# One scanned state for both channel halves, turned on TensorE and summed over states on VectorE

### Which function is being tuned?

```python
def step(h, inp):                       # the selective scan, per sequence
    dA_t, dBx_t, C_t = inp
    h = dA_t * h + dBx_t                # [b, 256 channels, 16 states]
    y = jnp.einsum('bdn,bn->bd', h, C_t)
    return (h, y)
# dA = exp(dt * A), dBx = dt * B * xs; B and C: 16 values for each token
y = ys.transpose(1, 0, 2) + xs * D
y = y * jax.nn.silu(res)
out = y @ W_out
...
# the block
h = _layernorm(x) * (1 + ca) + sa
x = x + ga * mamba(h)                   # 16 sequences, 256 tokens, 128 wide
h = _layernorm(x) * (1 + cb) + sb
x = x + gb * attention(h)               # 16 heads of 64, values and output through the top 2 of 8 experts
```

### Which lines change?

A chunk becomes one state for both halves of the channels (256 channels, 512 tokens). B is multiplied on VectorE as before, with B broadcast over the halves. After the scan, TensorE turns the scanned state with eight 128 x 128 transposes into two PSUM banks, so that tokens lie on the partitions, and VectorE adds each turned 128 x 256 block, times C as a scalar for each token, to an accumulator in SBUF: four operations a chunk. The C values are turned once a pair, and so is the accumulated sum, back to channels on partitions. The C rows are not loaded by DMA any more.

```diff
@@ -68,7 +68,7 @@
             return Signal(ctx.enter_context(nc.semaphore("s_" + name)), per)
 
 
-        bc_dram = nc.dram_tensor("bc_rows", [NP, 2 * NS, TP], F32).ap()
+        b_dram = nc.dram_tensor("b_rows", [NP, NS, TP], F32).ap()
         x1_dram = nc.dram_tensor("x1_rows", [NP, P, NT, DM], F32).ap()
         p_dram = nc.dram_tensor("proj_rows", [NP, P, NT * NE * DH], F32).ap()
         v_dram = nc.dram_tensor("mixed_rows", [NP, 2, P, 32, DH], F32).ap()
@@ -123,7 +123,8 @@
         dA = sb("dA", [P, 2, 2, 2, L])
         bx = sb("bx", [P, 3, 2, TP])
         Bb = sb("Bb", [P, 2, 2, TP])
-        Cb = sb("Cb", [P, 2, 2, TP])
+        CT = sb("CT", [P, NT, 2 * NS])
+        acc = sb("acc", [P, NT, DI])
         xb = sb("xb", [P, NT, DM])
         ga = sb("ga", [P, 2, DM])
         x1 = sb("x1", [P, NT, DM])
@@ -186,7 +187,7 @@
         def bank(name):
             return ctx.enter_context(nc.psum_tensor(name, [P, 512], F32))
 
-        Y = [bank("Y0"), bank("Y1")]
+        T = [bank("T0"), bank("T1")]
         S = [bank("S0"), bank("S1")]
         Q, PT, O, X = bank("Q"), bank("PT"), bank("O"), bank("X")
 
@@ -203,8 +204,9 @@
 
         s_dt, s_dtx, s_y0, s_sr2 = sig("dt"), sig("dtx"), sig("y0", 2), sig("sr2")
         s_bb = [sig("bb0", 64), sig("bb1", 64)]
-        s_cb = [sig("cb0", 64), sig("cb1", 64)]
-        s_dA, s_bm, s_scan, s_cm, s_nr = sig("dA", NCH), sig("bm", NCH), sig("scan", NCH), sig("cm", NCH), sig("nr", NCH)
+        s_dA, s_bm, s_scan, s_hst, s_acc = (sig("dA", NCH), sig("bm", NCH), sig("scan", NCH), sig("hst", 2 * NCH),
+                                            sig("acc", NT * NCH))
+        s_ctp, s_ct, s_yt = sig("ctp"), sig("ct"), sig("yt", 2)
 
         s_xb, s_ga, s_y1, s_y2, s_po, s_t1, s_x1, s_x1w = (sig("xb", 16), sig("ga", 16), sig("y1", 2), sig("y2"), sig("po"),
                                                            sig("t1"), sig("x1"), sig("x1w", 16))
@@ -304,8 +306,8 @@
         for c in range(NCH):
             t = 2.5 + (13 * c) // 8
             plan(t, ("M1", "chunk", c), vector=t + 1.5)
-            plan(t + 2.5, ("M1", "times_c", c))
-            plan(t + 4.5 if c < NCH - 1 else 31.0, ("M1", "sum", c))
+            plan(t + 2.0, ("M1", "flip", c))
+            plan(t + 3.0, ("M1", "acc", c))
         for e in ENGINES:
             PLAN[e].sort(key=lambda entry: entry[0])
 
@@ -361,20 +363,17 @@
                     sp.dma_start(xa[:, :, :], x_pairs[k]).then_inc(s_xa.sem, 16)
                 elif (stage, name) == ("M0", "xdbl"):
                     sp.wait_ge(s_xds.sem, s_xds.at(k, 1))
-                    sp.dma_start(bc_dram[k], xdbl[RK:RK + 2 * NS, :]).then_inc(s_bcw.sem, 16)
+                    sp.dma_start(b_dram[k], xdbl[RK:RK + NS, :]).then_inc(s_bcw.sem, 16)
                 elif (stage, name) == ("M1", "chunk"):
                     if a[0] % 2 == 0:
                         g = a[0] // 2
-                        rows = bc_dram[k, 2 * g:2 * g + 2, :]
+                        rows = b_dram[k, 2 * g:2 * g + 2, :]
                         if g == 0:
 
                             sp.wait_ge(s_dtx.sem, s_dtx.at(k, 1))
                         else:
                             sp.wait_ge(s_bm.sem, s_bm.at(k, 2 * (g - 1)))
                         sp.dma_start(Bb[:, g % 2], grow(rows, 0, P)).then_inc(s_bb[g % 2].sem, 16)
-                        rows = bc_dram[k, NS + 2 * g:NS + 2 * g + 2, :]
-                        sp.wait_ge(s_cm.sem, s_cm.at(k, 2 * (g - 1)))
-                        sp.dma_start(Cb[:, g % 2], grow(rows, 0, P)).then_inc(s_cb[g % 2].sem, 16)
                 elif (stage, name) == ("M2", "gate"):
                     if isinstance(k, int) and k == 0:
                         sp.wait_ge(su_pool.sem, su_pool.at(0, 16))
@@ -502,16 +501,36 @@
                     fill(b, s_rz, lag, m + 1)
                     pe.wait_ge(s_xds.sem, s_xds.at(k, 1))
                     nc.tensor.matmul(X[:, :], w_dt[:, m * P:(m + 1) * P], xdbl[0:RK, :], start=True, stop=True).then_inc(s_zt.sem, 1)
-                elif (stage, name) == ("M1", "sum"):
+                elif (stage, name) == ("M1", "start"):
+
+                    fill(b, s_ct, lag, 1)
+                    pe.wait_ge(s_xds.sem, s_xds.at(k, 1))
+                    for t in range(NT):
+                        last = nc.tensor.matmul(X[:, t * 2 * NS:(t + 1) * 2 * NS], xdbl[RK:RK + 2 * NS, t * P:(t + 1) * P],
+                                                ident[RK:RK + 2 * NS, RK:RK + 2 * NS], start=True, stop=True)
+                    last.then_inc(s_ctp.sem, 1)
+                elif (stage, name) == ("M1", "flip"):
+
                     c = a[0]
-                    m = c % 2
-                    if c < 2:
-                        pe.wait_ge(s_y1.sem, s_y1.at(k, m - 1))
-                    pe.wait_ge(s_cm.sem, s_cm.at(k, c + 1))
-                    for j in range(2):
-                        last = nc.tensor.matmul(Y[m][:, :], ident, bx[:, c % 3, j, :], start=(c < 2 and j == 0),
-                                                stop=(c >= NCH - 2 and j == 1))
-                    last.then_inc(s_nr.sem, 1)
+                    pe.wait_ge(s_scan.sem, s_scan.at(k, c + 1))
+                    for s in range(2):
+                        if c == 0:
+                            pe.wait_ge(s_y1.sem, s_y1.at(k, s - 1))
+                        else:
+                            pe.wait_ge(s_acc.sem, s_acc.at(k, NT * (c - 1) + 2 * (s + 1)))
+                        for h in range(2):
+                            t = 2 * s + h
+                            for m in range(HALF):
+                                last = nc.tensor.transpose(T[s][:, h * DI + m * P:h * DI + (m + 1) * P],
+                                                           bx[:, c % 3, m, t * P:(t + 1) * P], ident)
+                        last.then_inc(s_hst.sem, 1)
+                elif (stage, name) == ("M2", "gate"):
+
+                    pe.wait_ge(s_acc.sem, s_acc.at(k, NT * NCH))
+                    for m in range(HALF):
+                        for t in range(NT):
+                            last = nc.tensor.transpose(T[m][:, t * P:(t + 1) * P], acc[:, t, m * P:(m + 1) * P], ident)
+                        last.then_inc(s_yt.sem, 1)
                 elif (stage, name) == ("M2", "project"):
                     fill(b, s_t1, lag, 1)
                     pe.wait_ge(s_y2.sem, s_y2.at(k, 1))
@@ -700,6 +719,7 @@
                     act.wait_ge(s_xd.sem, s_xd.at(k, 1))
                     act.wait_ge(s_zt.sem, s_zt.at(k, 0))
                     act.wait_ge(s_bcw.sem, s_bcw.at(k, 0))
+                    act.wait_ge(s_ctp.sem, s_ctp.at(k, 0))
                     nc.scalar.activation(xdbl[:, :], X[0:RK + 2 * NS, :], ACT.Copy).then_inc(s_xds.sem, 1)
                 elif (stage, name) == ("M0", "dt"):
                     m = a[0]
@@ -715,15 +735,18 @@
                     nc.scalar.activation(flat, flat, ACT.Exp, scale=-1.0).then_inc(s_ez.sem, 1)
                     act.wait_ge(s_ez.sem, s_ez.at(k, 1))
                     nc.scalar.activation(flat, flat, ACT.Ln, bias=one).then_inc(s_lz.sem, 1)
+                elif (stage, name) == ("M1", "start"):
+                    act.wait_ge(s_ctp.sem, s_ctp.at(k, 1))
+                    act.wait_ge(s_acc.sem, s_acc.at(k, 0))
+                    nc.scalar.activation(CT[:, :, :].rearrange("p t n -> p (t n)"), X[:, 0:NT * 2 * NS], ACT.Copy).then_inc(s_ct.sem, 1)
                 elif (stage, name) == ("M1", "chunk"):
                     c = a[0]
-                    g, m = divmod(c, 2)
                     if c == 0:
                         act.wait_ge(s_dt.sem, s_dt.at(k, 1))
                     act.wait_ge(s_scan.sem, s_scan.at(k, c - 1))
-                    for j in range(2):
-                        last = nc.scalar.activation(dA[:, c % 2, j, :, 1:], dt2[:, m, :].rearrange("p (s t) -> p s t", s=2)[:, :, 1:],
-                                                    ACT.Exp, scale=a_neg[:, m, 2 * g + j:2 * g + j + 1])
+                    for m in range(HALF):
+                        last = nc.scalar.activation(dA[:, c % 2, m, :, 1:], dt2[:, m, :].rearrange("p (s t) -> p s t", s=2)[:, :, 1:],
+                                                    ACT.Exp, scale=a_neg[:, m, c:c + 1])
                     last.then_inc(s_dA.sem, 1)
                 elif (stage, name) == ("M2", "transpose"):
                     act.wait_ge(s_T2.sem, s_T2.at(k, 1))
@@ -973,28 +996,39 @@
                     nc.vector.tensor_copy(sres2[:, :, :], sres1[:, :, :]).then_inc(s_sr2.sem, 1)
                 elif (stage, name) == ("M1", "chunk"):
                     c = a[0]
-                    g, m = divmod(c, 2)
+                    g, n = divmod(c, 2)
                     if c == 0:
                         dve.wait_ge(s_dtx.sem, s_dtx.at(k, 1))
                     dve.wait_ge(s_bb[g % 2].sem, s_bb[g % 2].at(k, 16 * (g // 2 + 1)))
-                    dve.wait_ge(s_nr.sem, s_nr.at(k, max(c - 2, 0)))
```

(28 more changed lines are left out.)

### Where does the old version spend its time?

How to read it: one execution, slowest core, us unless ns; L and a number is a source line. 1 busy time by engine, 2 the same in 40 slices (tenths; PEclk the granted TensorE clock), 3 DMA queues, 4 the chain that set the end, 5 groups by cost and what they waited for, 6 DMA issues and landing times. The chain is left out here.

```text
span 1781.6 us, 25105 instructions
## 1 busy us (share of the span) xinstructions
PE 1459.3 (82%) x8187; PEld 1120.9 (63%) x8187; DVE 1228.8 (69%) x1496; ACT 812.7 (46%) x1998; POOL 211.1 (12%) x68
## 2 busy tenths in 40 slices
PE   3366566888989889889988899888988999988995
PEld 2112243657666667767666776667675777788885
DVE  0399888798869776876869775975878775523230
ACT  1322413544555445544555454544564454435551
POOL 0000030013010320113010210113011201030000
PEclk9867767888999999888999999997999999999996
DMA  3031334444452561634362552544363545334222
GB/s 63 20 135 58 112 88 118 91 109 123 95 107 78 127 148 36 138 86 129 85 122 88 141 113 54 132 110 104 78 126 97 130 95 88 69 82 74 44 47 46
DMA packets 242735, 168.71 MB, mean 95 GB/s; under 512 B 175280, under 2 KB 212384, under 8 KB 242592
## 3 DMA queue, kind: packets, MB, share of 16 engines
q1 hardware_dynamic: 76192, 124.97, 23.0%
q10 hardware_dynamic: 166400, 41.95, 17.6%
HBM read 120.21 MB, written 46.68 MB: 94 GB/s over the span
## 5 line engine op out<-in xcount | busy, mean ns | idle before, releaser
L1095 DVE TENSOR_REDUCE nmax<-S 128x2 f32<-128x512 f32 x256 | 175.6, 686 | 299.7 <-PE S L587 299.6
L512 PE MATMUL Y<-bx,cst 128*128 128x512 f32 x512 | 287.4, 690 | 47.5 <-DVE bx L992 47.5
L610 PEld LDWEIGHTS O<-v,PTs 128*128 128x128 f32 x2048 | 279.1, 198 | 64.5 <-issue 53.6
L587 PE MATMUL S<-hT,qs 128*128 128x256 f32 x1024 | 294.2, 414 | 25.1 <-DVE qs L1090 24.0
L985 DVE TENSOR_TENSOR_SCAN bx<-dA,bx 128x1024 f32<-128x1024 f32 x128 | 296.6, 2318 | 13.2
L808 ACT ACTIVATE Pm<-S,nmax 128x256 f32<-128x256 f32 x512 | 236.6, 470 | 106.8 <-DVE nmax L1095 90.0
L610 PE MATMUL O<-v,PTs 128*128 128x64 f32 x2048 | 265.3, 274 | 0.0
L725 ACT ACTIVATE dA<-dt,a_neg 128x510 f32<-128x510 f32 x256 | 169.9, 716 | 152.8 <-DVE bx L985 99.2
L587 PEld LDWEIGHTS S<-hT,qs 128*128 128x128 f32 x1024 | 191.8, 208 | 50.0 <-DVE qs L1090 29.4
L512 PEld LDWEIGHTS Y<-bx,cst 128*128 128x128 f32 x512 | 111.7, 224 | 177.2 <-issue 124.0
L596 PE MATMUL PT<-cst,Pm 128*128 128x128 f32 x1024 | 171.0, 293 | 62.1 <-ACT PTs L815 59.3
(11 more groups left out here) (121 smaller groups left out, 1425.7 us busy)
## 6 DMA issues: line engine op xcount, KB each, us to landing
Bb<-bc_rows SPq DMA_DIRECT2D x64, 512.0 KB, 4.5
Cb<-bc_rows SPq DMA_DIRECT2D x64, 512.0 KB, 5.6
mixed_rows<-V SPq DMA_DIRECT2D x64, 256.0 KB, 2.2
v<-mixed_rows ACTq DMA_DIRECT2D x64, 256.0 KB, 6.4
attn_rows<-attn SPq DMA_DIRECT2D x64, 256.0 KB, 2.5
A2b<-attn_rows ACTq DMA_DIRECT2D x64, 256.0 KB, 6.5
proj_rows<-V SPq DMA_DIRECT2D x32, 256.0 KB, 2.1
P<-proj_rows ACTq DMA_DIRECT2D x32, 256.0 KB, 6.4
```

What stands on the lines that cost most here:

```text
L512: last = nc.tensor.matmul(Y[m][:, :], ident, bx[:, c % 3, j, :], start=(c < 2 and j == 0), stop=(c >= NCH - 2 and j == 1))
L587: last = nc.tensor.matmul(S[i % 2][:, it * L:(it + 1) * L], qs[:, i // 2 % 2, i % 2, it * P:(it + 1) * P], hT2[:, s * L:(s + 1) * L], star ...
L610: last = nc.tensor.matmul(O[:, o:o + DH], PTs[:, i % 2, jt, it * P:(it + 1) * P], v[:, s, jt * H + h, :], start=(jt == 0), stop=(jt == 1))
L1095: nc.vector.tensor_reduce(nmax[:, i % 2, :], S[i % 2][:, :].rearrange("p (i j) -> p i j", i=2), AX.X, ALU.max, negate=True).then_inc(s_mx. ...
```

### What were the times without the change?

| | |
|---|---|
| median of 3 runs | 1776.49 us (1770.61 to 1781.92) |
| the profiled execution's own time | 1783.36 us |
| its span in the profile | 1781.6 us |
| TensorE matmul busy | 1459.3 us (82%) |
| TensorE weight load busy | 1120.9 us (63%) |
| VectorE busy | 1228.8 us (69%) |
| ScalarE busy | 812.7 us (46%) |
| GpSimd busy | 211.1 us (12%) |
| DMA | 168.71 MB, mean 95 GB/s |
| mean granted TensorE clock | 0.896 of full speed |

### What was predicted before the run?

It took TensorE and VectorE as both close to the limit, with chunk slots becoming a closed loop: 128 x 1.15 + 48 x 1 = 195 us, less 85 us taken back, net about 110 us slower. Forecast 1886 us, range 1775 to 1980.

### What happened to the run time?

The edit cost 16.2% of the run time.

The changed kernel takes 2069.95 us (median of 4, 2066.49 to 2076.91) against 1779.2 us for the kernel before, measured beside it: a ratio of 1.1621, interval [1.1567, 1.1676]. It is 16% slower, some 290 us. The direction was forecast, the size was not: 1886 us was predicted and 1980 us was the end of the range.

The account below looks back on a forecast made before the run.

Parts of the forecast that it names:

- the direction: Whole kernel: net about 110 us slower; chance of slower by over 1% 0.74, within 1% 0.09, faster 0.17.
- the loop: Slots with a chunk: maximum, B product, scan, transposes, turn and scores follow one another, about 7.0 us, with handshakes 7.3.
- the length of the loop: Slots with a chunk: 7.3 us with handshakes, about 1 us more in 6 of 16 chunks for the previous accumulation.
- the clock in the loop: TensorE behind the scan: transposes 1.2, turn 0.60, scores 1.03 us; the prediction names no clock term.
- what was taken back: Attention slots: 85 us off for VectorE work filling the wait, chunk slots already longer, and lighter TensorE shortening the others.
- its sum of 195 us: Slots with a chunk, against 6.15 us: 128 x 1.15 + 48 x 1 = 195 us.
- the net forecast: Whole kernel: 195 us of longer slots, 85 us taken back, about 110 us slower.
- a way to the other side: Chunk slots already filled beyond 7.3 us hide the wait; ends near 1715 us; faster by over 1% has 0.17.
- the work: TensorE roughly 1.0 us a chunk less, 130 us in all; VectorE 10 to 40 us more in all.

### Why the forecast had the direction and missed the size

**The main cause of the loss is the place of one step on one engine.** (A slot runs from one row maximum of attention on VectorE to the next; the turn is TensorE's transposition of the probabilities.) The changed kernel took 1.1621 of the time before, 2069.95 us against 1779.2 us, where 1886 us was forecast. The transposes of a chunk stand on TensorE in the slot in which VectorE scans it, ahead of the next turn and scores. TensorE then waits for the scan, and VectorE for the scores. With nothing changed but those transposes one slot later (the good order, below), the kernel takes 1771.94 us, 0.9931 [0.9887, 0.9976] of the kernel before, where the changed kernel takes 1.1621 of it. And the kernel before, with its old arithmetic but its C product and sum drawn into the scan's slot, took 2339.83 us (a single run) against 1771.97 us. The Trainium skill says in "Trainium Architecture — The Big Picture", section "What this means for kernel authors", that "A matmul on TensorE doesn't block a copy on VectorE unless you put a semaphore between them". The runs agree: the same instructions on the same engines differ by 298 us (2069.95 against 1771.94 us) by where the waiting one stands.

**Right: the loop.** The prediction read from the timeline before that the turn began 3.6 us ahead of the end of a scan which turn and scores would now have to follow, and forecast a closed loop of row maximum, B product, scan, transposes, turn, scores. The trace after shows it: 387.6 us of TensorE idle time ahead of the transposes, where the old sums had 47.5 us ahead of them.

**Missed: the length of the loop.** The prediction counted 7.3 us, and 8.3 us with the previous accumulation in it. Measured, such slots last 9.41 us and 10.70 us. Two terms were short. From the start of the row maximum to the end of the scan it took 5.54 us in slots without an accumulation, where 0.68 + 1.21 + 2.29 = 4.18 us was counted: other work of VectorE stands in its queue ahead of the scan and is in the loop too, in the mean of all these slots 0.30 us of copies for the queries, 0.20 us of layer norm and some 0.4 us of expert choice, and the B product itself takes 0.2 us more than counted. From the scan's end to the next row maximum it took 3.87 us, where 1.2 + 0.60 + 1.03 + 0.3 = 3.1 us was counted, and 5.61 us, not 4.1 us, with an accumulation between, which takes 1.65 us and was counted as 1 us.

**Missed: the clock in the loop.** The second term was short mostly because it was priced at full clock: without an accumulation between, the transposes took 1.61 us and the scores 1.46 us. TensorE's mean granted clock fell from 0.896 to 0.825 in the profiled executions. Two stretches of the changed kernel, the wait for one scan and accumulation, and the burst behind it, whole and in its two halves (us, PE busy, PEld busy, DVE, ACT, POOL, granted clock, DMA share, GB/s):

```profile
1044.40:1047.50 3.10, 0.67 (x12) 0.53 (x10) 3.05 (x4) 1.04 (x1) 0.00 (x0) 1.00 0.00 0
```

```profile
1047.50:1051.20 3.70, 3.51 (x18) 2.90 (x19) 0.81 (x4) 0.60 (x1) 0.00 (x0) 0.75 0.00 0
...
1047.50:1049.30 1.80, 1.61 (x13) 1.37 (x14) 0.79 (x3) 0.00 (x0) 0.00 (x0) 1.00 0.00 0
1049.30:1051.20 1.90, 1.90 (x8) 1.53 (x7) 0.02 (x1) 0.60 (x1) 0.00 (x0) 0.50 0.00 0
```

In the first TensorE does 0.67 us of work in 3.10 us and the clock is still full. In the second it works almost all the time at 0.75: up to 1049.30 us, through transposes and turn, the clock is still full (2.4 GHz), and from there on 0.50 (1.2 GHz), so that the scores take 1.87 us where they took 1.03 us at full clock. The Trainium skill's page "TensorE: Matmul & The Clock Gate" states, in "What's actually happening", that the slow level is the default and activity releases it; the runs agree: with one product in each of 72 waits, work that nobody needs, the changed kernel fell from 1.1621 to 1.1346 [1.1279, 1.1412], by 44 us. That bounds the clock's part from below. It was mainly the waits that lowered the clock and not the transposes themselves: the changed kernel's runs had a granted clock of 0.842 (median of 4), and with the transposes one slot later, and just as many of them, it was 0.884 (median of 10, 0.863 to 0.897), against 0.900 for the kernel before, measured beside it (median of 13, 0.893 to 0.910). The Trainium skill's page "TensorE: Matmul & The Clock Gate", in "Part 4: PE-mode transpose", states that transposes do not count as activity in the way products do; the 0.016 that is left would fit that, but no run separates it from the waits that are left.

**Missed: what was taken back.** The prediction took 85 us off its sum of 195 us, for VectorE work that fills the wait, for slots that were long already, and because a lighter TensorE shortens the slots without a scan. The second reason was sound, and too small: slots with a scan lasted 7.32 us before, not the mean of 6.15 us. The other two weren't: slots with a scan grew by 2.57 us, 2.62 us of it idle time, where the net forecast amounts to 0.86 us a chunk; and slots without one went from 4.89 to 5.01 us. The lighter TensorE gave nothing, as it went idle and then ran slower: its busy time rose from 1459.3 to 1477.6 us. In the good order it did fall, to 1389.4 us. The sum also priced all 128 chunks, where 96 stand beside attention; 96 x 2.57 = 247 us were lost there and 38.7 us before attention began.

**In part luck: the direction.** The counted loop, 7.3 us and in 6 of 16 chunks 1 us more, is 7.7 us in the mean, hardly over the 7.32 us that such slots took before. With the right base the same sum has 0.36 us a chunk and not 1.5 us, some 45 us before anything is taken back. The forecast also named a way to the other side, that the wait is hidden if VectorE's other work already fills these slots beyond 7.3 us. About that was so, with slots of 7.32 us and 0.68 us of VectorE idle time ahead of the next row maximum, and yet nothing was hidden: part of that work stands inside the loop, ahead of the scan, and not beside it. So the sign came from the right mechanism, but the 110 us came from a base and a loop that were both too short.

**Nearly right on VectorE, short on TensorE: the work.** Four accumulations took 1.65 us in the traces, a little over the forecast 1.4 to 1.6 us, and VectorE's busy time rose by 41.4 us, against 10 to 40 us. The eight transposes of a chunk took 218.2 / 128 = 1.70 us of TensorE where 1.2 us was forecast, and 1.39 us in the good order, so that they save 69 and 109 us against the old sums' 287.4 us, not 130 us. In the good order the added work costs nothing in the end, since the kernel is level with or a little under the one before: attention takes 36.9 us less, and 22.3 us more pass before it begins.

**Not settled:** why the order with both transposes and accumulation later, half a slot between an accumulation and the next transposes into its banks, still takes 1.0405 of the kernel before. A whole slot between them gives 0.9931, and half of the accumulation's width gives 1.0112; the wait for the banks is shown as the largest one there (90.2 us), but its share in time wasn't separated from VectorE's work. Nor was a second difference between the two orders: with the accumulation half a slot later it stands ahead of the scan, in the scan's own slot, in 9 of 16 chunks (7.06 us from row maximum to scan's end, against 5.59 us), and in the order with only the transposes later it stands behind the scan, in 6 of 16. Open too is why attention begins 19 to 22 us later than before in both of these orders.

### What carries over to other kernels?

In a pipeline of engines with fixed orders, find for each new wait which instruction stands right behind it, and what the producer needs from that one; if it closes a loop inside a slot, every item in the producer's queue ahead of the result is in the loop, whatever it is for. Put the consumer a slot later before judging the arithmetic: here that one number was worth 298 us, and the new arithmetic, well placed, 0.7% (0.2 to 1.1%). Compare the new loop with what the same slots take now, and not with the mean of all slots: here that was 7.32 us and not 6.15 us. And don't price the burst behind a new wait on TensorE from rows at full clock alone: here it ran at 0.75.

### What did the runs show of the hardware that was not expected?

An accumulation from PSUM (one scalar for each partition, a second input from SBUF) took 475 ns at 128x256 and 342 ns at 128x128, so 133 ns for 128 elements of a row and, if time grows evenly with the elements, about 209 ns that don't depend on the size. Transposes of 128 columns at full clock came at 1.04 to 1.09 us for eight, where two 512-column products for the same 1024 columns took 1.88 us. And useless work made a kernel faster: 72 extra products put into waits took 44 us off it, by the clock that the work behind them then had (granted 0.878 in the median, not 0.842).
